# Written keys added to the turned old keys in PSUM; every value tile merged as rows and passed through DRAM in pieces

### What is the reference?

```python
pos = kv_lens[:, None] + arange(32)
q = rope(rms(x @ Wq.T), pos);  k = rope(rms(x @ Wk.T), pos);  v = x @ Wv.T
blk, off = block_tables[b, pos // 16], pos % 16
k_blocks[blk, :, off] = k;  v_blocks[blk, :, off] = v            # the last writer of a row wins
k_all, v_all = k_blocks[block_tables], v_blocks[block_tables]     # 257 pages of 16 positions a sequence
allowed = (kpos <= pos) & (kpos > pos - 128)
x = x + (softmax(where(allowed, q @ k_all * 256 ** -0.5, -inf)) @ v_all) @ Wo.T
x = x + transposed_product(x, weights[subjects]) + bias[subjects]  # a 32x32 matrix of each subject
```

### What was edited?

Keys: the 96 merged key rows are not formed. GpSimd clears the written positions in all three gathered key tiles; TensorE turns the old rows into a PSUM bank and adds the new keys there with a second group of matmuls, whose `seq` now has 352 columns (96 + 128 + 128), one set for each tile. Values: all three tiles are merged as rows by VectorE with a predicated copy out of PSUM, and all of them go through DRAM in pieces to the last product's layout; no value is turned by TensorE and the patching gathers are gone. With these go: selection by matmuls of page ids of all 352 rows, ids of tile 2 before those of tiles 0 and 1, most 0/1 constants made by GpSimd instead of loaded, both query rotations on VectorE, the subject's weights all picked ahead of the pairs, and the tail's mask on GpSimd instead of ScalarE. The core of the diff:

```diff
-        turns = [("k", 2, q) for q in range(4)] + [("q", 0, 0), ("q", 1, 0)] + [("k", 0, q) for q in range(4)]
-        turns += [("k", 1, q) for q in range(4)] + [("v", 0, q) for q in range(4)] + [("q", 0, 1), ("q", 1, 1)]
-        turns += [("main", 0, q) for q in range(4)]
+        turns = [("rows", 2, 0), ("rows", 2, 1)] + [("k", 2, q) for q in range(4)] + [("rows", 0, 0), ("rows", 0, 1)] + [("k", 0, q) for q in range(4)]
+        turns += [("rows", 1, 0), ("rows", 1, 1), ("product", 0, 2), ("product", 0, 3)] + [("k", 1, q) for q in range(4)]
+        turns += [("q", 0, 0), ("q", 1, 0)]
+        early = len(turns)
+        turns += [("q", 0, 1), ("q", 1, 1)]
...
         @block.sync
+            def store_window(tile):
+                for h in range(2):
+                    sp.wait_ge(*took(turns.index(("rows", tile, h))))
+                    cols = slice(ROW // 2 * h, ROW // 2 * h + ROW // 2)
+                    sp.dma_start(window_v[tile, :, cols], vg[:, tile, cols]).then_inc(window_stored[tile], 16)
...
         GpSimd
+            def clear_written(dst, tile, got):
+                n = rows_of[tile]
+                pool.wait_ge(got[tile], 16)
+                rows = dst[0:n, tile, :].rearrange("p (o d) -> p o d", o=BLOCK)
+                g.tensor_tensor(rows, rows, keep[0:n, tile, :].unsqueeze(2).broadcast_to([n, BLOCK, P]), ALU.mult).then_inc(old_ready, 1)
...
+            pool.wait_ge(keep_ready, 2)
+            g.tensor_scalar(fresh[0:NENT, 2, :], keep[0:NENT, 2, :], -1.0, 1.0, ALU.mult, ALU.add)
+            g.tensor_scalar(fresh[:, 0:2, :], keep[:, 0:2, :], -1.0, 1.0, ALU.mult, ALU.add).then_inc(fresh_ready, 1)
+            clear_written(kg, 2, got_kg)
+            clear_written(kg, 0, got_kg)
...              # limits and rope tables, as before
+            clear_written(kg, 1, got_kg)
             pool.wait_ge(subj_ready, 1)
             pool.wait_ge(got_l1, 16 * 2 * BT)
-            pick_weights(range(0, 2))
-            pool.wait_ge(stored_k, 32)
-            for tile in range(2):
-                pool.wait_ge(got_kg[tile], 16)
-                patch_gathered(tile, kg, scratch_k, patched_k)
-            pick_weights(range(2, 4))
-            ...                      # the same for the values, then the second query rotation
+            for n in range(NSUB):
+                ...                  # two tensor_tensor of 128x256 each
+            for n in range(3):
+                tail_mask(n)
...              # in the pairs
-                if n < NSUB // 2:
-                    pick_weights(range(NSUB // 2 + n, NSUB // 2 + n + 1))
-                if n == NSUB // 2 - 1:
-                    for r in range(BT):
-                        spread_weights(r)
+                if n < BT:
+                    spread_weights(n)
+                if n + 3 < NPAIR:
+                    tail_mask(n + 3)
...
         VectorE
+            def merge(u):
+                kind, tile, half = turns[u]
+                n, (b0, b1) = rows_of[tile], banks_of[u]
+                dve.wait_ge(turned, u + 1)
+                dve.wait_ge(got_vg[tile], 16)
+                dve.wait_ge(fresh_ready, 1)
+                rows = vg[0:n, tile, 1024 * half:1024 * half + 1024].rearrange("p (n o d) -> p n o d", n=4, o=2)
+                new = fresh[0:n, tile, 8 * half:8 * half + 8]
+                v.copy_predicated(rows, new.rearrange("p (n o) -> p n o", o=2).unsqueeze(3).broadcast_to([n, 4, 2, P]),
+                                  PB[0:n, b0:b1 + 1, :].rearrange("p o (n d) -> p n o d", n=4)).then_inc(dve_took, 1)
...
         TensorE
+            def turn_merged(u):
+                kind, tile, q = turns[u]
+                rows, at = rows_of[tile], seq_at[tile]
+                for w in before(u) + before(u + 1):
+                    pe.wait_ge(*took(w))
+                if q == 0:
+                    pe.wait_ge(old_ready, {2: 1, 0: 2, 1: 3}[tile])
+                    pe.wait_ge(seq_ready, NTILE)
+                for odd in range(2):
+                    for i in range(4):
+                        o = BLOCK // 2 * (q // 2) + 2 * i + odd
+                        t.matmul(PB[:, banks_of[u + odd][0], rows * i:rows * i + rows], kg[0:rows, tile, P * o:P * o + P], ident[0:rows, 0:rows],
+                                 start=(i == 0), stop=False, is_transpose=True, skip_group_check=True)
+                pe.wait_ge(k_roped, q + 2)
+                for i in range(4):
+                    for odd in range(2):
+                        half = slice(64 * odd, 64 * odd + 64)
+                        ins = t.matmul(PB[:, banks_of[u + odd][0], rows * i:rows * i + rows], kv[half, 2 * q + i, 0:P], seq[half, 2 * q + i, at:at + rows],
+                                       start=False, stop=True, tile_position=(64 * odd, 0), skip_group_check=True)
```

More of the change, by code:

```diff
@@ L104 @@
 CONST, COLS = shape_constants()
-EARLY = COLS["ident"][1]
+LENS = {"entry": (0, NROW), "token": (NROW, NROW + 1), "all": (NROW + 1, NROW + 1 + B), "subject": (NROW + 1 + B, NROW + 1 + 2 * B)}
 def build(nc, x, table, kv_lens, subjects, biasT, w_qkvT, w_oT, q_gain, k_gain, k_blocks, v_blocks, l1_wT, const,
@@ L128, in cst, with lns @@
             return C[0:rows, COLS[name][0]:COLS[name][1]]
-        ints = sb("ints", [P, 2, B], I32)
+        lens_i = sb("lens_i", [P, LENS["subject"][1]], I32)
+        def lns(name):
+            return lens_i[:, LENS[name][0]:LENS[name][1]]
+        iota = sb("iota", [P, NBLK])
+        ident = sb("ident", [P, P])
+        ones = sb("ones", [P, P])
+        later, selA, selB = sb("later", [NENT, NENT]), sb("selA", [NENT, P]), sb("selB", [NENT, P])
+        same_quad = sb("same_quad", [P, P])
         tab = sb("tab", [P, NROW, NBLK], I32)
@@ L150, in build @@
         mask = sb("mask", [P, NPAIR, 2 * NPOS])
+        seq = mask[:, NTILE:2 * NTILE, :]
         rqS = sb("rqS", [P, NPAIR, G])
@@ L260, in build @@
         block = ctx.enter_context(nc.Block())
-        kv_banks, q_banks = (0, 1, 2, 4), (5, 6, 7, 4)
-        comp_k_banks, comp_v_banks = (0, 1, 2, 3), (5, 6, 0, 1)
-        turns = [("k", 2, q) for q in range(4)] + [("q", 0, 0), ("q", 1, 0)] + [("k", 0, q) for q in range(4)]
-        turns += [("k", 1, q) for q in range(4)] + [("v", 0, q) for q in range(4)] + [("q", 0, 1), ("q", 1, 1)]
-        turns += [("main", 0, q) for q in range(4)]
-        bank_of = [2, 3, 7, 4, 5, 6, 0, 1, 2, 3, 4, 5, 6, 7, 4, 5, 6, 7, 4, 5, 6, 7, 4, 5]
-        by_dve = [u >= 10 and kind != "q" and q % 2 == 1 for u, (kind, tile, q) in enumerate(turns)]
-        norm_bank = 7
+        xT_banks, kv_banks, q_banks = (4, 5, 6, 0), (1, 2, 3, 4), (5, 6)
+        turns = [("rows", 2, 0), ("rows", 2, 1)] + [("k", 2, q) for q in range(4)] + [("rows", 0, 0), ("rows", 0, 1)] + [("k", 0, q) for q in range(4)]
[3 more added lines that the diff above has]
+        turns += [("q", 0, 1), ("q", 1, 1)]
+        banks_of = ([(0, 1), (2, 3)] + [(7,), (4,), (5,), (6,)]) * 2 + [(0, 1), (2, 3), (7,), (4,)] + [(5,), (6,), (7,), (4,)]
+        banks_of += [(0,), (1,), (5,), (6,)]
+        by_dve = [kind == "rows" or (q % 2 == 1 and kind == "k" and tile == 1)
+                  for kind, tile, q in turns]
+        norm_bank, id_bank = 4, 7
+        seq_at = {2: 0, 0: NENT, 1: NENT + P}
+        rows_of = {2: NENT, 0: P, 1: P}
         def took(u):
@@ L305, in _ @@
                 sp.dma_start(l1b[rows, :], biasT).then_inc(got_l1, 16)
[L307 to L311, removed]
+            sp.dma_start(woT[:, :, :], w_oT).then_inc(got_wo, 16)
+            for h in range(2):
+                sp.wait_ge(*took(h))
+                cols = slice(ROW // 2 * h, ROW // 2 * h + ROW // 2)
+                sp.dma_start(scratch_v[:, cols], vg[0:NENT, 2, cols]).then_inc(stored_v, 16)
             tails = scratch_v.rearrange("(b j) n -> b (j n)", j=NWR).rearrange("b (p d) -> p b d", d=P)
-            window = window_v.rearrange("(b j) n -> b (j n)", j=BACK).rearrange("b (p d) -> p b d", d=P)
+            window = window_v.rearrange("t (b j) n -> (t b) (j n)", j=BACK).rearrange("b (p d) -> p b d", d=P)
             def load_tails(k):
@@ L409, in rope_tables @@
[L409 to L414 removed]
+            pool.wait_ge(ids_ready, 1)
@@ new lines, in tail_mask @@
+            def tail_mask(n):
+                g.tensor_scalar(mask[:, n, P:NPOS], iota[:, P:NPOS], upper[:, n:n + 1], 0.0, ALU.add, ALU.max).then_inc(tail_mask_ready, 1)
+            pool.wait_ge(qss_ready, 2)
+            pool.wait_ge(turned, turns.index(("product", 0, 3)) + 1)
+            g.memset(prob[:, :, :, NPOS:SECOND], 0.0).then_inc(zeroed, 1)
+            quads = iota[:, 0:P].rearrange("p (c t) -> p c t", t=T)[:, :, 0:1].broadcast_to([P, BT, T])
+            link(g.tensor_scalar(same_quad[:, :].rearrange("p (c t) -> p c t", t=T), quads, cst("quad"), None, ALU.is_equal))
@@ L503, in _ @@
-            v.tensor_copy(c_p[:, :], c_i[:, :]).then_inc(c_ready, 1)
-            link(v.tensor_copy(first[:, :], first_i[:, :]))
```

(212 more changed lines are left out.)

480 lines of the change are left out of this document (199 added, 281 removed).

### Where does the old version spend its time?

The page is one execution under the profiler, slowest core; times in us unless marked ns, Lnnn a source line. Parts: engine busy times, 40 slices in busy tenths (PEclk is TensorE's granted clock), DMA queues, the critical chain, the costliest instruction groups (busy, mean ns, idle before and its releaser), DMA issues.

```text
span 124.1 us, 3664 instructions
## 1 busy us (share of the span) xinstructions
PE 100.7 (81%) x1394; PEld 76.7 (62%) x1394; DVE 77.0 (62%) x277; ACT 82.4 (66%) x274; POOL 62.9 (51%) x96
## 2 busy tenths in 40 slices
PE   6978679999997666299867783799898989998861
PEld 6967547987776555197754462566565657675540
DVE  1474984699844992077248676176868686878421
ACT  0538350969999939738966897555979797767110
POOL 0014678850392896965406899642535354444400
PEclk9999955999999999959999999959999999999999
DMA  2999499999252656279999000000200020001111
GB/s 63 283 326 307 61 256 243 359 422 422 119 170 88 177 185 153 82 259 211 228 195 170 6 0 5 3 3 5 85 5 0 5 73 17 0 5 43 44 48 42
DMA packets 11489, 16.04 MB, mean 129 GB/s; under 512 B 1886, under 2 KB 9662, under 8 KB 10558
## 3 DMA queue, kind: packets, MB, share of 16 engines
q1 hardware_dynamic: 9264, 8.96, 27.5%
q0 software_dynamic: 1376, 6.44, 16.1%
q10 hardware_dynamic: 832, 0.41, 1.4%
HBM read 15.66 MB, written 3.67 MB: 156 GB/s over the span
## 4 chain that ended last, share of the span: by engine, by line
PE 30%; ACT 20%; POOL 14%; DVE 13%; DMA 11%; issue 10%; ACTq 1%; POOLq 0%; DVEq 0%
ACT xboth L826 8%; PE PB L1054 7%; DMA tab<-in_table 7%; PE PB L882 6%; POOL xboth L459 5%; DMA scratch_v<-vg 4%; ACT vg L782 4%; PE PB L1019 4%; PE PB L1015 3%; PE PB L1038 2%; PE PB L1044 2%; POOL wbd L450 2%; POOL qsw L440 2%; POOL qs L442 2%; ACT kg L782 2%
## 5 line engine op out<-in xcount | busy, mean ns | idle before, releaser
L459 POOL TENSOR_TENSOR xboth<-xboth,rden 128x352 f32<-128x352 f32 x32 | 24.1, 772 | 29.2 <-DVE rden L669 29.2
L826 ACT ACTIVATE xboth<-masked,low 128x176 f32<-128x176 f32 x64 | 27.5, 431 | 12.3 <-DVE low L663 9.3
L663 DVE CUSTOM_DVE_ANT_0 masked<-PB,mask,rqS 128x176 f32<-128x176 f32 x64 | 21.4, 390 | 0.2 <-PE PB L1005 0.2
L676 DVE COPY xboth<-PB 128x512 f32<-128x512 f32 x16 | 11.1, 691 | 14.0 <-PE PB L1019 14.0
L1005 PE MATMUL PB<-kT,qT 32*64 32x176 f32 (+2 forms) x384 | 10.0, 290 | 3.7 <-ACT kT L290 3.7
L826 ACT ACTIVATION_READ_ACCUMULATOR xboth<-masked,low 128x1 f32 x64 | 12.0, 188 | 0.0
L1019 PE MATMUL PB<-C,xboth 128*128 128x128 f32 x64 | 12.0, 276 | 0.0
L1054 PE MATMUL PB<-woT,qs 128*128 128x256 f32 x32 | 10.0, 439 | 2.4 <-ACT qs L840 2.4
L1015 PE MATMUL PB<-C,xboth 128*128 128x128 f32 x32 | 9.9, 311 | 2.2 <-DVE vg L286 1.0
L882 PE MATMUL PB<-wT,xboth 128*128 128x256 f32 x32 | 10.2, 481 | 0.0
L1005 PEld LDWEIGHTS PB<-kT,qT 32*64 32x64 f32 x384 | 6.0, 136 | 6.6 <-ACT kT L290 3.9
(11 more groups left out here) (183 smaller groups left out, 224.0 us busy)
## 6 DMA issues: line engine op xcount, KB each, us to landing
v2t<-scratch_v SPq DMA_DIRECT2D x8, 192.0 KB, 6.8
xn<-in_x SPq DMA_DIRECT2D x2, 512.0 KB, 6.3
window_v<-vg SPq DMA_DIRECT2D x1, 1024.0 KB, 5.0
vg<-window_v SPq DMA_DIRECT2D x2, 512.0 KB, 7.3
scratch_k<-kg SPq DMA_DIRECT2D x2, 384.0 KB, 3.2
scratch_v<-vg SPq DMA_DIRECT2D x2, 384.0 KB
out<-xn SPq DMA_DIRECT2D x3, 256.0 KB, 2.2
wT<-in_w_qkvT SPq DMA_DIRECT2D x1, 512.0 KB, 9.5
```

What stands on the lines that cost most here:

```text
L459: nc.gpsimd.tensor_tensor(pr, pr, rden[:, n, 2 * j:2 * j + 2].unsqueeze(2).broadcast_to([P, 2, NPOS]), ALU.mult).then_inc(normed, 1)
L663: v.tensor_tensor_reduce(masked[:, n % 3, g, :], PB[:, g, 0:NPOS], mask[:, n, P * (g % 2):P * (g % 2) + NPOS], rqS[:, n, g:g + 1], 3e38, A ...
L676: v.tensor_copy(pT[:, n % 2, 0:512], PB[:, 4, :]).then_inc(p_main_ready, 1)
L826: a.activation(prob[:, n % 3, g // 2, SECOND * (g % 2):SECOND * (g % 2) + NPOS], masked[:, n % 3, g, :], ACT.Exp, scale=-1.0, bias=low[:, ...
```

### What were the times without the change?

| | |
|---|---|
| time, median of 3 runs | 127.4 us (124.95 to 128.22) |
| the profiled execution: its time, its span | 126.0 us, 124.1 us |
| busy: TensorE, VectorE, ScalarE, GpSimd | 81%, 62%, 66%, 51% |
| mean DMA rate | 129 GB/s |

### What happened to the run time?

Slower: a run takes 10.9% more time than it did.

The changed kernel took 138.9 us (median of 10, 136.81 to 141.0), the kernel before 126.0 beside it (median of 10). The ratio is 1.109, with a 95% interval of 1.097 to 1.121: slower by 11%. The profiled execution took 140.8 us, its span is 139.0. Executions of one kernel differ by 2 to 7 us here, and this one is among the longer ones, with a lower mean granted clock than most (0.86): by the spans the loss is 14.9 us, by the medians 12.9.

What follows compares the result with a forecast made beforehand. The last store waits for sixteen pairs, delayed by the run-up and a POOL block; after the change POOL decides the first masking. Gains of 1.5, 3, 1 and 0.5, sum 6, take 127.4 to 121.5 us, between 116.5 and 128.

Steps and rivals of the forecast that it cites:

- The set-up ... gives perhaps 0.5.: Set-up at the kernel's start: smaller constants and the last pages' ids first save perhaps 0.5 us.
- decides the first masking, at 57 to 58: Run-up: POOL's clearing (14 us), subject products (10) and limits, tables, masks (6) make first masking 4.5 us later than 53.31.
- its way to the other side: Ahead of the loop: POOL at half speed beside DVE, first masking at 65 or later, time 130; slower given 0.17.
- DVE ... is ready near 55.: Run-up: DVE, with six merges of 1.2 us, both query rotations and wider selections, is ready near 55, so POOL decides.
- 5.6 and 3 and 1 us: Pairs: pair 0's turn after 5.5 us instead of 11.1; spread POOL block gives 3; ACT without tail masks 1.
- 5.6 won less 4.5 lost: Pair 0's turn: shorter wait after masking against masking 4.5 us later, near 63, entered as 1.5 us earlier.

### Why was the prediction wrong?

The main cause of the slowdown is two waits in the run-up that the forecast had no term for. Both delay the first masking, VectorE's first operation on the scores, which came at 78.71 us instead of 53.31. The four loads of single lengths, which replaced sums on VectorE, made VectorE start at 13.66 us instead of 4.72; with the lengths summed from one load again the first masking came 8.9 us earlier and the kernel took 132.8 us instead of 138.9. While GpSimd clears old key rows, VectorE's products stand still: with the clearing left out as well the first masking came another 9.1 earlier (69.77 to 60.64), and the kernel took 122.0 us, beside 126.6 for the kernel before. That the 9.1 is the hold shows in two products, which took 6.01 and 3.83 us with the clearing, and 0.29 and 0.42 undisturbed: 9.1 us more. In the spans of the profiled executions:

| from the first masking of one kernel to another | us |
|---|---|
| loads of single lengths (78.71 less 69.77) | +8.9 |
| clearing on GpSimd (69.77 less 60.64) | +9.1 |
| other added work in the run-up (60.64 less 53.31) | +7.3 |
| from the first masking to the end (60.3 less 70.8) | -10.5 |
| sum; the spans differ by 139.0 - 124.1 = 14.9 | +14.8 |

The first row is the least certain, as the profiled execution of the changed kernel was one of its longer ones. By the medians of all runs the loads cost 6.1 us and the clearing 10.8; the four loads added to the kernel before cost 9.1.

- **"The set-up ... gives perhaps 0.5."** This step failed most, by its sign and by 6 to 9 us. It looked at the smaller constants and at the order of the ids, and did not ask what the first operation of VectorE waits for. In the kernel before that was one load of the lengths; in the changed one it is five. Added alone to the kernel before they cost 9.1 us. It is not one wait only: the transposes of x then ran at the lower of TensorE's levels (granted clock 0.50 from 16 to 18 us, which is 1.2 GHz, TensorE having stood idle from 7.4 to 16.0) and eight of them took 1.94 us instead of 1.06.
- **POOL (GpSimd) clears three 2048-wide tiles at 4.7 us each and decides the first masking, at 57 to 58.** The work was priced too high (3.6 to 3.8 us a tile) and the mechanism was another. GpSimd stood idle for 12.7 us ahead of the first masking of the changed kernel. It cost time because VectorE's products with both inputs in SBUF, the on-chip memory, stood still beside the clearing: 2.44, 3.69 and 4.59 us for what takes 0.29, 0.29 and 0.81, 9.3 in all. With the clearing cut into pieces of 128 columns (134.8 us) the 128x128 products took 0.29 to 0.49, and only then did GpSimd decide, at 7.7 us a tile: VectorE waited 3.3 us for it.
  The forecast did name a slowing of the two beside each other, as its way to the other side, but on GpSimd and by half its speed. What it lost time by was VectorE, which stopped altogether. GpSimd is held too, as in the kernel before, where a sum of 0.73 us took 1.60 beside a VectorE product; in the changed kernel that was off the path. The Trainium skill, SBUF — State Buffer, section "SBUF: two separate sides", calls the port pair of the two engines "an exclusive lock, not a bandwidth split", taken for the whole instruction, also by VectorE operations with two SBUF inputs against a GpSimd operation that reads SBUF. The trace agrees: the held products end 0.14, 0.14 and 0.29 us behind the clearing's end, and shorter instructions shorten the hold. The hold can be longer than one instruction: with the lengths from one load a product stood through two clearings, 6.01 us.
- **"DVE ... is ready near 55."** With the lengths from one load and no clearing the first masking came at 60.6, so the rest of the run-up was underestimated by 3 to 6 us, depending on whether it is held against 57.8 or 55. Part of it is TensorE's order: VectorE stood 3.7 us for the second half of the queries, projected only behind the rows of tile 1.
- **Behind the first masking nothing interrupts the pairs, which gives 5.6 and 3 and 1 us.** This held: 9.6 forecast, 10.5 measured. Pair 0's turn follows the masking after 4.2 us (78.71 to 82.89) instead of 11.1, which is 6.9 of the 10.5. In every kernel that has the change 60 to 62 us lie between the first masking and the end, and 70.8 in the kernel before. (The sum has a small slip: 5.6 won less 4.5 lost is 1.1, and 1.5 was entered.)

With both waits gone the changed kernel was near the 121.5 us that were forecast. It does not bear the forecast out, as the clearing that the forecast paid for was missing from it.

What stays open is what the kernel takes with the clearing on ScalarE, which was busy for 2.4 and 2.9 of the 10 us from 40 and from 50 us on. That was not tried. The 122.0 us is a bound without the clearing, not a kernel to use. Of the kernels that do all the work the fastest of the changed ones had both edits, the lengths from one load and the clearing in pieces: 126.9 us, level with the kernel before.

### What carries over to other kernels?

Before pricing the work that a diff moves, look for what the first instruction of each engine waits for, and count its loads: a replaced computation of under 2 us can be cheaper than four tiny loads that share the queues with the large ones. When work moves to GpSimd, ask what VectorE does in the same stretch, not only whether GpSimd has time; a busy row whose duration is a multiple of its twin elsewhere is a wait, and shows in no list of idle time. Where two waits lie one behind the other, as here, removing each alone and both together shows whether they add. Cutting a GpSimd instruction shortens the hold but costs GpSimd time, so it pays only as far as GpSimd has time to spare; only pieces of 128 columns were tried.

### What did the runs show of the hardware?

- Loads of 480 single 4-byte elements and one of 32 lengths to every partition, issued from 0.72 to 4.3 us, landed at about 13.6 us while SyncE's queue loaded x (1 MB), tables and weights, and at about 8.5 us with all of these held back until then; the one broadcast load without the four others was there at about 4.35 us, with x not held back. The four loads have 1.9 KB to move. The Trainium skill, DMA: Bandwidth & Descriptors, section "Queues, rings and completion order", says that each DMA engine goes round the queues packet by packet; that the lengths land 5.2 us earlier when the other queue is held back agrees with it.
- A GpSimd `tensor_tensor` of 96x2048 takes 3.6 us, and beside it a VectorE product of two SBUF inputs did not end before it did, in seven such products of three kernels. Before the change a GpSimd product of 128x1024 ran from 52.28 to 54.64 beside VectorE's maskings of 0.40 each, which read PSUM and were not held.
- As 16 instructions of 128 columns the same clearing takes 7.7 us instead of 3.6. A piece takes 0.40 us alone, and 0.85 beside a VectorE product of 0.90.
